# Interaction tower: sums in groups of two and four, part of the row sums on GpSimd, the fields' copies in a ring

## The edit

`BATCH_UNITS` is replaced by a table, `SUM_GROUPS`: 17 groups of 4 or 2 units a chunk. `ORDER` has other strings with as many fields and batch units. `VECTOR_SUMS` is a list for the whole program: DVE sums three batch units of chunk 0 (units 5, 27, 46) and none later. GpSimd sums three in each of chunks 1 and 2 and six in chunk 3 (`POOL_UNITS`), with a new function `fold_rows`: it halves each row by an addition, in place, five times, then adds the last two numbers into `z_rows`. A fold stands in GpSimd's list before a gather of a number worked out from `GATHERED_AT`. ACT sums the other 21, 21, 21 and 18. `prod` has 8 slots instead of 6, `rows_prod` 5 instead of 4, and `emb` is a ring of 20 couples instead of two halves of 16. The head's third and fourth piece stand behind units 25 and 57.

```diff
-ORDER = ["", "ff", "bbbb", "bfbbfb", "fffbbfff", "bfbbfffbff", "bbffbbffbfbf", "fffbffbbfbffff"]
+ORDER = ["", "ff", "bbbb", "fbffbf", "bbfbbbfb", "fffbffbfbb", "fbbffffbffbf", "bfffbffbfbffff"]
...
-SUM_UNITS = [8, 52]
...
-BIL_RING, PROD_RING, ROWS_RING, IN_RING = 3, 6, 4, 4
-BATCH_UNITS = 2
...
+SUM_UNITS = [[5, 27, 46], [], [], []]
+POOL_UNITS = [[], [5, 35, 44], [5, 35, 44], [5, 20, 34, 39, 47, 57]]
+GATHERED_AT = [80, 97, 168, 236, 290]
+VECTOR_SUMS = [q * NB + max(v for v in range(NB) if BATCHED[v] <= u) for q in range(CHUNKS) for u in SUM_UNITS[q]]
+POOL_SUMS = [q * NB + BATCHED.index(u) for q in range(CHUNKS) for u in POOL_UNITS[q]]
...
+FOLDS = 5
+
+BIL_RING, PROD_RING, ROWS_RING, IN_RING = 3, 8, 5, 4
+
+SUM_GROUPS = [4, 2, 4, 2, 2, 2, 2, 2, 2, 2, 2, 2, 2, 2, 4, 2, 2]
...
+EMB_RING = COUPLES + 4
...
+def emb_at(q, c):
+    return (q * COUPLES + c) % EMB_RING
...
+def gathers_before(v):
 
     q, r = divmod(v, NB)
-    return q * NV + sum(1 for x in VECTOR_SUMS if x < r)
+    return GATHERED_AT[q] + (GATHERED_AT[q + 1] - GATHERED_AT[q]) * BATCHED[r] // NU
...
-    return unit_at((b + 1) * BATCH_UNITS - 1) + REDUCE_LAG
+    return unit_at(group_end(b) - 1) + REDUCE_LAG
...
-PIECE_UNITS = [9, 14, 32, 56]
+PIECE_UNITS = [9, 14, 25, 57]
...
+            def fold_rows(v):
+
+                q, r = divmod(v, NB)
+                _, part, t = UNITS[BATCHED[r]]
+                rows = rows_prod[:, v % ROWS_RING, :, :]
+                pool.wait_ge(unit_multiplied, q * NU + BATCHED[r] + 1)
+                if q:
+                    pool.wait_ge(turned, q)
+                else:
+                    pool.wait_ge(rows_cleared, 1)
+                folds = FOLDS * pool_sums_before(v)
+                width = EMBED // 2
+                while width > 1:
+                    pool.tensor_tensor(rows[:, :, 0:width], rows[:, :, 0:width], rows[:, :, width:2 * width], ALU.add)\
+                        .then_inc(rows_folded, 1)
+                    folds += 1
+                    pool.wait_ge(rows_folded, folds)
+                    width //= 2
...
+                    last = pool.tensor_tensor(z_rows[:, t, half, col:col + count].unsqueeze(2),
+                                              rows[:, first:first + count, 0:1], rows[:, first:first + count, 1:2],
+                                              ALU.add)
...
+            for g in range(NQUAD * 4 * CT):
+                for v in POOL_SUMS:
+                    if gathers_before(v) == g:
+                        fold_rows(v)
+                gather(g)
...
-                    dve.wait_ge(batch_reduced, (a - PROD_RING) // BATCH_UNITS + 1)
+                    dve.wait_ge(batch_reduced, group_of(a - PROD_RING) + 1)
...
+                elif v in POOL_SUMS:
+                    dve.wait_ge(pool_summed, pool_sums_before(v) + 1)
...
-                pe.wait_ge(unit_multiplied, unit_at((b + 1) * BATCH_UNITS - 1) + 1)
+                pe.wait_ge(unit_multiplied, unit_at(group_end(b) - 1) + 1)
...
+                if pool_sums_before((q + 1) * NB):
+                    pe.wait_ge(pool_summed, pool_sums_before((q + 1) * NB))
```

More of the change, by code:

```diff
@@ L71 @@
 FIRST_PARTS = [UNITS[u][1] for u in BATCHED if UNITS[u][2] == 0]
-SUM_UNITS = [8, 52]
-VECTOR_SUMS = {max(v for v in range(NB) if BATCHED[v] <= u) for u in SUM_UNITS}
-NV, NA = len(VECTOR_SUMS), NB - len(VECTOR_SUMS)
-BIL_RING, PROD_RING, ROWS_RING, IN_RING = 3, 6, 4, 4
-BATCH_UNITS = 2
-BATCHES = NS // BATCH_UNITS
-GROUP_BATCHES = 32 // BATCH_UNITS
+SUM_UNITS = [[5, 27, 46], [], [], []]
[3 more added lines that the diff above has]
+POOL_SUMS = [q * NB + BATCHED.index(u) for q in range(CHUNKS) for u in POOL_UNITS[q]]
+assert not set(VECTOR_SUMS) & set(POOL_SUMS)
+FOLDS = 5
+BIL_RING, PROD_RING, ROWS_RING, IN_RING = 3, 8, 5, 4
+SUM_GROUPS = [4, 2, 4, 2, 2, 2, 2, 2, 2, 2, 2, 2, 2, 2, 4, 2, 2]
+BATCHES = len(SUM_GROUPS)
+GROUP_ENDS = [sum(SUM_GROUPS[:b + 1]) for b in range(BATCHES)]
+assert GROUP_ENDS[-1] == NS
+GROUP_BATCHES = GROUP_ENDS.index(32) + 1
 REDUCE_LAG = 3
@@ L100, in vector_sums_before, with pool_sums_before, scalar_sums_before, group_of @@
 def vector_sums_before(v):
-    q, r = divmod(v, NB)
-    return q * NV + sum(1 for x in VECTOR_SUMS if x < r)
+    return sum(1 for x in VECTOR_SUMS if x < v)
+def pool_sums_before(v):
+    return sum(1 for x in POOL_SUMS if x < v)
+def scalar_sums_before(v):
+    return v - vector_sums_before(v) - pool_sums_before(v)
+def gathers_before(v):
+    q, r = divmod(v, NB)
+    return GATHERED_AT[q] + (GATHERED_AT[q + 1] - GATHERED_AT[q]) * BATCHED[r] // NU
+def group_of(a):
+    q, r = divmod(a, NS)
+    return q * BATCHES + sum(1 for end in GROUP_ENDS if end <= r)
+def group_end(b):
+    q, r = divmod(b, BATCHES)
+    return q * NS + GROUP_ENDS[r]
 def unit_at(a):
@@ new lines, in fold_rows @@
+            def fold_rows(v):
[15 more added lines that the diff above has]
+                    width //= 2
+                first = 0
+                while first < 16:
+                    half, col = batch_place(part, first)
+                    count = min(16 - first, LEFT - (col - (32 - LEFT)) % 32)
+                    last = pool.tensor_tensor(z_rows[:, t, half, col:col + count].unsqueeze(2),
+                                              rows[:, first:first + count, 0:1], rows[:, first:first + count, 1:2],
+                                              ALU.add)
+                    first += count
+                last.then_inc(pool_summed, 1)
@@ L430, in multiply @@
                 k, m, c = PARTS[part]
[L431 removed]
+                x_y = bil[BANKS_OF["unit", u]]
                 dve.wait_ge(unit_done, u + 1)
@@ L532, in bilinear @@
                 wait_banks(("unit", u))
-                out, e = bil[BANKS_OF["unit", u]], emb[:, q % 2, :, :]
+                out = bil[BANKS_OF["unit", u]]
                 if kind == "batch":
@@ L536, in bilinear @@
                         rows = slice(s * EMBED, (s + 1) * EMBED)
-                        last = pe.matmul(out[:, s, :], e[rows, m, t * P:(t + 1) * P],
+                        last = pe.matmul(out[:, s, :], emb[rows, emb_at(q, m), t * P:(t + 1) * P],
                                          k_sb[rows, 2 * part:2 * part + 4, :].rearrange("p n h -> p (n h)"),
@@ L551, in bilinear @@
                             j = 2 * k + 1 if s == 0 else 2 * k
-                        last = pe.matmul(out[:, s, i * CHUNK:(i + 1) * CHUNK], k_sb[rows, n, :], e[rows, j, :],
+                        last = pe.matmul(out[:, s, i * CHUNK:(i + 1) * CHUNK], k_sb[rows, n, :], emb[rows, emb_at(q, j), :],
                                          start=True, stop=True)
```

65 lines of the change are left out of this document (35 added, 30 removed).

## What the kernel has to compute

```python
e = jnp.stack([tbl_0[ids[:, 0]], ..., tbl_31[ids[:, 31]]], axis=1)
p, q = e[:, ROW_IDX], e[:, COL_IDX]          # all pairs of 32 fields
z = jnp.einsum('bne,hne,bnh->bn', p, kernel, q)
h = jnp.concatenate([z, dense_ctx], axis=1)
h = jnp.maximum(h @ W_top1 + b_top1, 0.0)    # 512 -> 512
h = jnp.maximum(h @ W_top2 + b_top2, 0.0)    # 512 -> 256
y = h @ W_top3                               # 256 -> 1
```

## The kernel as it stood

| | |
|---|---|
| median of 3 runs | 434.04 us (434.03 to 434.91) |
| the profiled execution | 433.44 us, span 431.6 us |
| PE busy | 386.8 us (90%) |
| ACT busy | 350.7 us (81%) |
| DVE busy | 338.0 us (78%) |
| POOL busy | 242.2 us (56%) |
| granted TensorE clock | 0.999 of full speed |

### Profiler output for the unedited kernel

How to read it: one execution, slowest core, us unless ns; L and a number is a source line. 1 busy time by engine, 2 the same in 40 slices (tenths; PEclk the granted TensorE clock), 3 DMA queues, 4 the chain that set the end, 5 groups by cost and what they waited for, 6 DMA issues and landing times.

```text
span 431.6 us, 9783 instructions
## 1 busy us (share of the span) xinstructions
PE 386.8 (90%) x2912; PEld 218.4 (51%) x2912; DVE 338.0 (78%) x369; ACT 350.7 (81%) x2850; POOL 242.2 (56%) x260
## 2 busy tenths in 40 slices
PE   0224789999989999999989999999989999999997
PEld 0113344546454655645554655655555655655556
DVE  1033898999988879699888879699888869799841
ACT  1000799999994999999983999999974999999971
POOL 5777777777777777777777777777770000000000
PEclk9999999999999999999999999999999999999999
DMA  4677992111111111111111111111110000000000
GB/s 120 157 168 162 200 261 58 30 25 29 28 27 29 30 26 30 25 29 30 25 30 30 25 30 29 26 30 25 30 30 2 1 2 1 2 3 0 2 2 0
DMA packets 13637, 19.29 MB, mean 45 GB/s; under 512 B 5584, under 2 KB 6928, under 8 KB 13584
## 3 DMA queue, kind: packets, MB, share of 16 engines
q0 software_dynamic: 8192, 8.40, 10.0%
q1 hardware_dynamic: 5392, 10.27, 10.0%
HBM read 18.65 MB, written 0.00 MB: 43 GB/s over the span
## 4 chain that ended last, share of the span: by engine, by line
PE 66%; ACT 20%; POOL 5%; DVE 3%; issue 3%; DMA 2%; DVEq 0%
PE bil L552 24%; ACT rows_prod L365 19%; PE bil L537 16%; PE z_ps L572 13%; PE side_ps L597 5%; POOL gathered L345 5%; PE side_ps L602 3%; DVE prod L447 2%; PE bil L520 2%; DMA gathered<-in_tbl,ids_sb 1%; PE bil L633 1%; PE z_ps L587 1%; PE bil L657 1%; PE side_ps L607 1%; DVE rows_prod L438 1%
## 5 line engine op out<-in xcount | busy, mean ns | idle before, releaser
L365 ACT ACTIVATE rows_prod<-rows_prod 128x64 f32<-128x64 f32 x1408 | 336.1, 245 | 56.0 <-DVE rows_prod L438 56.0
L345 POOL DMA_INDIRECT gathered<-in_tbl,ids_sb x256 | 242.0, 945 | 80.3 <-issue 77.7
L365 ACT ACTIVATION_READ_ACCUMULATOR rows_prod<-rows_prod 128x1 f32 x1408 | 269.3, 191 | 0.0
L552 PE MATMUL bil<-emb,k_sb 64*128 64x256 f32 x1280 | 163.9, 392 | 6.3 <-DVE emb L426 5.5
L447 DVE TENSOR_TENSOR prod<-bil,emb 128x1024 f32<-128x1024 f32 x128 | 151.3, 1214 | 8.6 <-PE bil L552 8.4
L552 PEld LDWEIGHTS bil<-emb,k_sb 64*128 64x128 f32 x1280 | 120.0, 190 | 65.2 <-issue 38.8
L438 DVE TENSOR_TENSOR rows_prod<-bil,gathered 128x1024 f32<-128x1024 f32 x96 | 115.2, 1215 | 28.2 <-PE bil L537 27.8
L537 PE MATMUL bil<-k_sb,emb 64*128 64x512 f32 x384 | 99.6, 610 | 1.6 <-DVE inner L458 1.6
L572 PE MATMUL z_ps<-prod,sel_sb 128*32 128x512 f32 x576 | 86.0, 604 | 0.2 <-ACT z_sb L375 0.2
L537 PEld LDWEIGHTS bil<-k_sb,emb 64*128 64x128 f32 x384 | 33.5, 186 | 32.0 <-DVE prod L447 16.9
L520 PE MATMUL bil<-ident_sb,gathered 64*128 64x64 f32 x256 | 15.2, 241 | 33.1 <-DMA gathered<-in_tbl,ids_sb 33.1
(11 more groups left out here) (31 smaller groups left out, 72.3 us busy)
## 6 DMA issues: line engine op xcount, KB each, us to landing
k_sb<-in_k_blocks SPq DMA_DIRECT2D x24, 256.0 KB, 4.8
gathered<-in_tbl,ids_sb POOLq DMA_INDIRECT x256, 2.4
k_sb<-in_k_blocks SPq DMA_DIRECT2D x8, 192.0 KB, 5.8
inner<-in_dense_rows SPq DMA_DIRECT2D x64, 1.0 KB
w_sb<-in_w SPq DMA_DIRECT2D x1, 1024.0 KB
k_sb<-in_k_blocks SPq DMA_DIRECT2D x8, 64.0 KB, 4.7
w_sb<-in_w SPq DMA_DIRECT2D x1, 512.0 KB
ids_sb<-in_ids SPq DMA_DIRECT2D x1, 128.0 KB, 2.0
```

Source lines behind the costliest of these rows:

```text
L345: pool.indirect_dma_start(gathered[:, q % 2, t, field * EMBED:(field + 1) * EMBED], None, tables[field], bass.IndirectOffsetOnAxis(ap=ids_ ...
L365: last = act.activation(row, row, ACT.Copy, accum_out=z_rows[:, t, half, col:col + 1])
L552: last = pe.matmul(out[:, s, i * CHUNK:(i + 1) * CHUNK], k_sb[rows, n, :], e[rows, j, :], start=True, stop=True)
```

## Expected

PE was taken as the bound from 59 us on. Merges in chunks 1 to 3 (3.1), two boundaries (1.0) and chunk 0 (0.7) sum to 4.8 us, giving 429.2 us against the median of 434.04; range 427.0 to 432.8.

## On the chip

The edit saved 1.2% of the run time.

The changed kernel takes 428.84 us in the median (428.54 to 429.51, 4 runs) where the kernel before took 434.48 (434.03 to 435.26, 4 runs with the new one): a ratio of 0.9876, with a 95% interval of 0.9862 to 0.9890. The profiled execution took 428.66 us, its span is 426.9 (before 431.6). The forecast was 429.2, between 427.0 and 432.8, and faster.

What follows compares the result with a forecast made beforehand.

Steps and rivals of the forecast that it cites:

- Merged groups: On PE, a group of four sums replaces two pairs, saving 0.34 us; three merges a chunk save 1.02 us.
- The new order keeps 64 units and each quad's place: Changed order of units and moved third and fourth head pieces, costed at 0 us each.
- the sum of PE's chunk: PE's units, sums, transposed quads, head, turn and a 1.54 us idle add up to the 96.7 us window.
- Rival 4: New PE stalls in the changed order of units eat the merges; the change does nothing, 434.0 us; chance 0.06.
- DVE's sums: Sums taken off DVE in chunks 1 to 3: nothing directly where PE bounds, 0.5 us at each chunk boundary.
- Chunk 0: 0.7: Chunk 0 gains 0.7 us: merges 0.7, boundary 0.5, turn 0.3, less about 0.8 for DVE's extra sum.
- DVE's extra sum: A third DVE sum in chunk 0, charged between 0 and 1.2 us, taken as about 0.8.
- ACT's 7 units at nothing: ACT loses 7 units in all, 27 us, costed at nothing because PE covers it.
- The fold, 5 us, with ends 1.2 and 11: One GpSimd fold takes 5 us, between 1.2 and 11; all folds hidden, costing 0 us.
- Rival 1: First fold is late and PE waits for quad 4 of chunk 1, losing 3.9 us: 433.1; chance 0.09.
- Rival 2: GpSimd's additions hold DVE up and the kernel ends slower, 441.3 us; chance 0.06.
- Rival 3: DVE is the real bound; merges bring nothing, removed sums bring 6.0 us: 428.0; chance 0.07.

Runs made afterwards that it cites:

- pairs: The change with all sums in 20 pairs a chunk again; 434.99 us, ratio to before 1.0028.
- no_pool: The change with no sums on GpSimd; in chunks 1 to 3 DVE sums units 8 and 50 and ACT 22; 430.56 us, ratio 0.9912.
- old_order: The change with the order of units of the kernel before, GpSimd's folds at batch units of that order; 434.12 us, ratio 1.0001.
- old_head: The change with the head's third and fourth piece behind units 32 and 56, as before; 431.95 us, ratio 0.9949.
- early: The change with the second quad of chunks 1 to 3 transposed one unit earlier by PE; 426.92 us, ratio 0.9829.
- before_load: The kernel before with 60 additions of 512 elements on GpSimd, on spare memory, behind the last gather; 434.46 us, ratio 1.0009.
- groups_only: The kernel before with only the new groups of sums and the rings of fields and products; 432.93 us, ratio 0.9963.
- order_only: The change with sums in pairs, DVE sums at units 8 and 50 of every chunk and no GpSimd sums; 442.17 us, ratio 1.0183.
- late: The change with five more GpSimd additions of 512 elements, on spare memory, behind the first fold; 430.81 us, ratio 0.9919.

## Looking back

### Why the prediction was right, and where it was not

One step undone at a time, the change loses in chunk 1: groups 1.00, order of units 1.08, place of the head 1.02, GpSimd's folds 0.51 us. These make 3.6 us, but the whole change gains 1.24. So the parts pay only together. (The rings were undone alone in no run, and no run has the old order and the old head places with the folds.)

- *Merged groups: 0.34 us each, 1.02 a chunk.* Right in size: 1.85 us measured for a group of four, 1.00 to 1.02 a chunk between pairs and the change, and a group costs what was forecast. That chunk 3's whole gain is 1.02 too is a coincidence, since the folds' 0.54 of no_pool is in it as well.
- *"The new order keeps 64 units and each quad's place ... 0 us each."* This step failed. Order and head's place were costed at nothing, and without either the whole change gains only 0.16 or 0.22 us in chunk 1 (old_order 96.59, old_head 96.53 against 96.75). The step behind it is the sum of PE's chunk: 96.7 us of pieces in a window of 96.7 showed that PE has no idle in the kernel before, and I took it that what PE issues less must come off. It does not where DVE, at 1.13 us a unit from start to start (160.29 to 163.69 for three), is already as far behind as the banks allow; old_head shows this at one place and no_pool at another, and for old_order it is inferred. A unit's 0.86 us and DVE's backlog have to be followed from head piece to head piece, not summed over the chunk. Rival 4 named this and had 0.06; in old_order it is the measured result, 434.12.
- *DVE's sums: nothing where PE is the bound, 0.5 a boundary.* The place was wrong. The idle at a chunk's start shrank by 0.13 us, since it is mostly the chain of unit 64's products and the copy behind them, as early shows. The sums are worth 0.5 us a chunk all the same, but at the one behind unit 50 (no_pool), and in chunk 3 too. For chunks 1 and 2 the forecast was 1.02 + 0.5 each, and 1.24 and 1.23 were measured: 0.6 us too much in all.
- *Chunk 0: 0.7.* This step failed as well: 1.25 was measured, and by another way. The prediction took PE as the bound from 59 us on and ACT as its equal only by a tie. But ACT never pauses from its first row sum of chunk 0 to its last, and PE's weights wait for it ahead of the turn, 1.03 us before and still 0.90 in the change. ACT's first row sum, in the timeline of before:

```profile
45.95 0.26 ACT L365 ACTIVATE rows_prod<-rows_prod 128x64 f32<-128x64 f32 x1 [42.11 <-DVE rows_prod L438]
```

and of the change:

```profile
48.51 0.26 ACT L443 ACTIVATE rows_prod<-rows_prod 128x64 f32<-128x64 f32 x1 [46.42 <-DVE rows_prod L517]
```

From there to the turn it is 84.67 us with 22 units (84.69 in before_load, and 84.66 in groups_only, which has the merges) and 80.86 with 21 (80.85 in old_head, 80.87 in early): 3.81 us for one unit. The change's ACT starts 2.56 us later, on a later unit, and 3.81 - 2.56 is the 1.25. Merges, boundary and DVE's extra sum, of which the 0.7 was added up, do not set this time. They keep PE within it: pairs and old_order turn 2.4 and 2.2 us later than their ACT would allow, and in no_pool, where quad 4 landed late, PE is the last too (71.00 us from its start at 58.66 to the turn).
- *ACT's 7 units at nothing.* Right in chunks 1 to 3, in the change and in no_pool; in chunk 0 the one unit less is what pays, as just said. It has a condition that I had missed, ACT's copy of `z_ps`: with pairs and 22 units it is late four times, 6.0 us (order_only).
- *The fold, 5 us, with ends 1.2 and 11.* 3.6 us. Rival 1, a late first fold: the prediction gave a fold 7.1 us before PE waits, and a fold of 3.6 with 4.2 us to spare (late) makes 7.8. Rival 2, GpSimd holding DVE up: excluded by before_load for products of this kind. Rival 3, DVE as the only bound: its number, 428.0, missed by 0.8, and pairs speaks against it, where unmerged sums cost 1.00 us a chunk, but a part of its argument was right, as said.

So 4.8 us was forecast and 4.7 found in the span, and that the total is so close is luck: chunks 1 and 2 gave 0.6 us less than forecast and chunk 0 gave 0.6 more, by ACT. Only the cost of a merged group and the hidden fold are right with their reasons, and the merges pay on a condition that I had not seen.
